# Head experts: up products on 64 rows each, issued for two units at a time

**Profiler page.** The page is one execution under the profiler, slowest core; times in us unless marked ns, Lnnn a source line. Parts: engine busy times, 40 slices in busy tenths (PEclk is TensorE's granted clock), DMA queues, the critical chain, the costliest instruction groups (busy, mean ns, idle before and its releaser), DMA issues.

```text
span 1645.8 us, 44836 instructions
## 1 busy us (share of the span) xinstructions
PE 1468.3 (89%) x18328; PEld 898.9 (55%) x18328; DVE 1098.0 (67%) x2798; ACT 1251.6 (76%) x1537; POOL 360.8 (22%) x280
## 2 busy tenths in 40 slices
PE   3455988998899999999999999998988999999996
PEld 2345978988545555555555555554434555555553
DVE  6997576676545657657565765665777787778763
ACT  0444435555899999999999999999965677767764
POOL 7541674030400201102020110000011222122222
PEclk9776999999999999999999999999999999999999
DMA  9502122532432444443244443325000000000000
GB/s 315 167 1 72 41 84 76 134 91 71 99 68 71 112 95 87 98 90 79 72 112 96 90 98 89 72 46 138 13 4 1 7 7 7 1 8 7 8 4 10
DMA packets 71949, 112.73 MB, mean 68 GB/s; under 512 B 14656, under 2 KB 56896, under 8 KB 71360
## 3 DMA queue, kind: packets, MB, share of 16 engines
q1 hardware_dynamic: 65600, 95.09, 23.5%
q0 software_dynamic: 6144, 14.76, 2.9%
HBM read 41.36 MB, written 18.35 MB: 36 GB/s over the span
## 4 chain that ended last, share of the span: by engine, by line
PE 41%; ACT 25%; issue 15%; DVE 8%; DMA 1%; DVEq 0%; POOL 0%; ACTq 0%; SPq 0%; POOLq 0%
ACT C_probs L2221 23%; PE C_ps_s L1422 7%; PE C_ps_s L1431 7%; PE C_ps_o L2112 4%; PE C_ps_s L865 4%; PE C_ps_s L852 3%; PE C_ps_o L1447 2%; PE C_ps_s L2097 2%; PE C_ps_p L1412 2%; PE C_ps_s L832 2%; PE C_ps_p L2054 1%; PE C_ps_s L821 1%; DVE C_den_t L2393 1%; ACT D_hidden L1510 1%; DVE D_gated L1650 1%
## 5 line engine op out<-in xcount | busy, mean ns | idle before, releaser
L2221 ACT ACTIVATE C_probs<-C_ps_s 128x1024 f32<-128x1024 f32 x832 | 767.9, 1100 | 13.1 <-PE C_ps_s L2097 12.8
L2112 PE MATMUL C_ps_o<-C_probs,C_values 128*16 128x256 f32 x6656 | 440.4, 382 | 1.9 <-DVE C_o_t L2389 1.2
L1510 ACT ACTIVATE D_hidden<-C_ps_s,D_b_up 128x1024 f32<-128x1024 f32 x256 | 275.5, 1114 | 133.1 <-PE C_ps_s L1422 132.9
L2097 PE MATMUL C_ps_s<-C_queries,C_keys 32*128 32x256 f32 x3328 | 211.7, 328 | 27.7 <-ACT C_probs L2221 26.0
L2112 PEld LDWEIGHTS C_ps_o<-C_probs,C_values 128*16 128x16 f32 x6656 | 154.2, 96 | 140.6 <-issue 5.2
L2097 PEld LDWEIGHTS C_ps_s<-C_queries,C_keys 32*128 32x128 f32 x3328 | 127.0, 183 | 158.0 <-ACT C_probs L2221 136.2
L2266 POOL TENSOR_TENSOR C_o_t<-C_o_t,C_den_t 128x512 f32<-128x512 f32 x32 | 46.8, 1462 | 675.6 <-DVE C_den_t L2393 675.6
L1422 PE MATMUL C_ps_s<-D_up_in,D_w_up_r 128*128 128x512 f32 x512 | 185.4, 443 | 2.1 <-ACT D_hidden L1510 2.1
L1525 POOL TENSOR_TENSOR D_gated<-D_gated,D_gated 128x1024 f32<-128x1024 f32 x32 | 76.3, 2383 | 322.3 <-DVE D_gated L1650 322.3
L1422 PEld LDWEIGHTS C_ps_s<-D_up_in,D_w_up_r 128*128 128x128 f32 x512 | 77.4, 190 | 110.6 <-ACT D_hidden L1510 88.2
L1431 PE MATMUL C_ps_s<-D_hidden,D_w_down 128*32 128x512 f32 x1024 | 137.0, 608 | 0.8 <-ACT D_hidden L1510 0.8
(11 more groups left out here) (311 smaller groups left out, 2222.1 us busy)
## 6 DMA issues: line engine op xcount, KB each, us to landing
C_keys<-C_k_hi SPq DMA_DIRECT2D x128, 200.1 KB, 4.2
C_ctx_t<-ctx_t_dram SPq DMA_DIRECT2D x16, 800.5 KB, 4.6
C_keys<-C_k_lo SPq DMA_DIRECT2D x64, 200.1 KB, 4.1
B_sorted_rows<-B_zeros SPq DMA_DIRECT2D x2, 2944.0 KB, 14.7
B_unit_in<-B_sorted_rows SPq DMA_DIRECT2D x46, 128.0 KB, 2.4
B_result_rows<-B_unit_out SPq DMA_DIRECT2D x46, 128.0 KB
C_queries<-C_q_hi SPq DMA_DIRECT2D x128, 32.0 KB, 2.2
B_w_up<-L_ffn_w_up_dram SPq DMA_DIRECT2D x1, 2304.0 KB
```

The source lines that it names most:

```text
L1510: nc.scalar.activation(hidden[:, u % RING, :, :], ps_u[u % 2][:], ACT.Gelu, bias=b_up[:, u % PAIRS:u % PAIRS + 1]).then_inc(s_hid, 1)
L2097: m = T.matmul(ps_s[bank(k, 2 * step + j // 2)][:, j % 2, i, :], keys[rows, parity, g, kt * P:(kt + 1) * P], queries[rows, parity, g, :], ...
L2112: m = T.matmul(ps_o[32 * j:32 * j + 2 * DK, g % 2, :], values[:, parity, kt, g * HG + j, :], probs[:, slot(parity, 2 * step + j // 2), j % ...
L2221: nc.scalar.activation(probs[:, slot(parity, n)], ps_s[bank(k, n)][:], ACT.Exp, scale=SCORE_SCALE1).then_inc(s_exp, 1)
```

**Timings so far.**

| what | before |
|---|---|
| median of three runs | 1656.99 us (1650.79 to 1658.23) |
| profiled execution, its own time | 1647.92 us |
| its span | 1645.8 us |
| busy share of the span: PE, ACT, DVE | 89%, 76%, 67% |
| 1400 to 1500 us: PE, ACT, DVE busy | 97.34, 70.39, 76.25 us |
| 1400 to 1500 us: granted TensorE clock | 1.00 |

**Reference program.**

```python
h = x @ Wm + bm
t = h.reshape(bs * L_ * H, HD)                 # H = 8 heads, HD = 16
w = jax.nn.softmax(t @ expert_emb, axis=-1)    # E = 16 experts
topw, topi = jax.lax.top_k(w, K)               # K = 2
hmid = jax.nn.gelu(jnp.einsum('td,edi->tei', t, W1) + b1, approximate=False)   # I = 64
eo = jnp.einsum('tei,eio->teo', hmid, W2) + b2
sel = jnp.take_along_axis(eo, topi[:, :, None], axis=1)
out = (sel * topw[:, :, None]).sum(axis=1).reshape(bs, L_, d) @ Wo + bo
```

**Change tried.** Each of a unit's two matmuls now reads the 64 rows of its own head, of the weights and of the input. The products of units u and u+1 are issued one after the other at even u, ahead of the other work of unit u; at odd u none are issued. In the first block units 0 and 1 are still issued by the stage before.

```diff
             for s in range(2):
-                m = T.matmul(ps_u[u % 2][:, s, :], w_up_r[:, s, pair, :], up_in[:, parity, hp, :],
+                rows = slice(64 * s, 64 * s + 64)
+                m = T.matmul(ps_u[u % 2][:, s, :], w_up_r[rows, s, pair, :], up_in[rows, parity, hp, :],
                              start=True, stop=True)
             m.then_inc(s_up, 1)
...
             for u in range(UNITS):
-                if not first or u >= 2:
+                if u % 2 == 0 and (not first or u >= 2):
                     up(k, parity, u)
+                    up(k, parity, u + 1)
                 if u in at:
                     n, (kind, arg) = at[u]
```

**Forecast.** TensorE was taken to pace the head experts, though not alone: VectorE fills half of each 6.22 us four-unit cycle. Gains of 36 x 0.4 = 14 us, plus a little at the ends, made 15 of 1657: 1642 us, range 1624 to 1659.

**Effect.** Slower: a run takes 1.4% more time than it did.

The kernel became slower: 1677.24 us (median of four runs, 1672.87 to 1681.33) against 1656.87 us before (1650.79 to 1658.23), a ratio of 1.0135 (95% interval 1.0109 to 1.0161; the two medians alone give 1.0123). The profiled execution after took 1681.33 us, its span 1679.2 us.

A forecast was written before the change was run, and what follows sets the result against it.

The forecast's parts named there:

- The two row halves overlap, about 0.65 us for a pair of units: Up products on TensorE: matmuls reading separate row halves overlap, an estimated 0.32 us a unit against 0.54 before.
- The strongest way to slower that was named: Up products: row halves do not overlap, a pair costs 1.1 us, 64 groups lose 55 us; slower in all given 0.14.
- Where VectorE takes a step of the choice behind the gating, no gain: Four-unit groups with a choice step after gating: VectorE's 2.54 us stays, and a 0.65 us pair replaces one 0.54 us unit.
- Where no such step follows, 0.4 us gained in each of 36 groups, 14 us in all: Groups without a choice step, about 4 of 8 in seven blocks, all 8 in the last: TensorE's 2.54 us becomes 2.14.
- ScalarE has room, and TensorE's wait for the gelu of the earlier unit just closes in time: ScalarE beside the paired up products: busy about 70 us in 100, its wait for the earlier unit just closes in time.

**Why the prediction was wrong.**

The forecast was 15 us faster, 1642 us; the kernel became 20 us slower, 1677.24 us, outside the range of 1624 to 1659 us.

The main cause: issuing units 8 and 9 back to back puts unit 9's up products ahead of all other work of unit 8, where they wait for a gelu that is queued behind the exponent on ScalarE. So TensorE stands still for 1.29 us or more in each of the seven blocks (of eight) in which ScalarE takes an exponent (9.5 us in all), and its granted clock then stands at 0.50 for about 3 to 7 us. With only that pair issued singly, the kernel took 1659.51 us, 1.0032 of before instead of 1.0135: 1.03 of the 1.35 per cent, some 17 us. With the wait left as it was but filled by repeated matmuls, it took 1667.22 us (1.0084).

The five blocks between ScalarE's second and seventh exponent, each with the same work, tell the parts apart. They took 267.49 us before and 285.43 after; with the wait filled 276.37, at a clock of 1.00; with units 8 and 9 issued singly 270.02. Per block that is 1.8 us of clock, 1.3 us of wait, and 0.5 us net over its groups. Over the whole kernel clock and wait come out about equal, 0.51 and 0.52 per cent, each with an uncertainty of some 0.3.

Step by step:

- *The two row halves overlap, about 0.65 us for a pair of units.* Right: 0.66 us after the change, and the up products' busy time went from 185.4 to 104.1 us. The strongest way to slower that was named, no overlap and 1712 us, did not happen; the one that did was not named.
- *Where VectorE takes a step of the choice behind the gating, no gain.* Right in kind: in the group looked at, the half from the gating to the second gate placement stayed at 2.54 us. The other half, from there to the next gating, where TensorE was to hold its time, grew from 3.68 to 3.88 us, half of it the pair (0.66 us, where one unit took 0.57), half the product behind it, which holds TensorE 0.66 instead of 0.55 us.
- *Where no such step follows, 0.4 us gained in each of 36 groups, 14 us in all.* Wrong, and with it went nearly the whole forecast gain. TensorE's work from the output products to the second gate placement was to take 2.14 us instead of 2.54; the timeline of such a group after the change gives 2.60 us:

```profile
1383.56 0.71 PE L1448 MATMUL C_ps_o<-D_wo,D_gated 128*128 128x128 f32 x4
1384.20 0.73 PE L1423 MATMUL C_ps_s<-D_up_in,D_w_up_r 64*128 64x512 f32 x4
1384.87 0.51 PE L1412 MATMUL C_ps_p<-D_gate_t,D_place_g 128*128 128x512 f32 x1
1385.21 0.61 PE L1448 MATMUL C_ps_o<-D_wo,D_gated 128*128 128x128 f32 x4
1386.16 0.50 PE L1412 MATMUL C_ps_p<-D_gate_t,D_place_g 128*128 128x512 f32 x1 [0.34 <-DVE D_gate L1582]
```

  The output products hold TensorE 0.64 us, not 0.36, since they stand straight behind the down products and no longer behind a unit's 128-row matmuls, under which their weights were loaded; and from one gate placement to the next it takes 1.29 us, not 1.13, the placement's own weight load uncovered too. The whole group took 6.27 us, against 6.17 before, and a group of the last block, where all eight were to gain, 5.85 against 5.73. The row halves alone, in the old order, gained nothing either: 1658.94 us, 1.0031 of before. The weight load (PEld) of a gate placement behind up products, before and then after:

```profile
1341.51 0.19 PEld L1412 LDWEIGHTS C_ps_p<-D_gate_t,D_place_g 128*128 128x128 f32 x1
...
1341.74 0.39 PE L1412 MATMUL C_ps_p<-D_gate_t,D_place_g 128*128 128x512 f32 x1
```

```profile
1359.04 0.19 PEld L1412 LDWEIGHTS C_ps_p<-D_gate_t,D_place_g 128*128 128x128 f32 x1 [0.36 <-issue]
1359.04 0.50 PE L1412 MATMUL C_ps_p<-D_gate_t,D_place_g 128*128 128x512 f32 x1
```

  It started 0.23 us ahead of its matmul before the change, and together with it after. The Trainium skill, "TensorEngine Tiling (Array Packing)", section "Tiling Modes", says that changing the tiling mode drains the engine. The trace agrees as far as the weight load goes, which no longer runs under the matmuls ahead.
- *ScalarE has room, and TensorE's wait for the gelu of the earlier unit just closes in time.* Wrong, and this is the step that turned the sign. It was read from ScalarE's average share (70 us in 100). It held everywhere but at the exponent: all seven waits of up products for a gelu after the change stand there. Between the gelus of units 6 and 7 ScalarE loads a table (1.28 us), takes the exponent (0.63 us) and loads the gelu's table again (1.28 us). Before, unit 9 was issued behind a gate placement and output products, and waited 0.24 us there; paired, it waits 1.29 us. Before, then after:

```profile
1330.04 0.73 PE L1422 MATMUL C_ps_s<-D_up_in,D_w_up_r 128*128 128x512 f32 x2 [0.24 <-ACT D_hidden L1510]
```

```profile
1343.44 0.79 PE L1423 MATMUL C_ps_s<-D_up_in,D_w_up_r 64*128 64x512 f32 x2 [1.29 <-ACT D_hidden L1512]
```

  The Trainium skill, "ScalarE: Activation LUTs", section "What ACT_TABLE_LOAD costs", puts a load at about 1283 ns, and a whole switch, with a drain, at about 2.66 us. The trace agrees on the load, at 1.28 us; the next gelu starts 1.30 us after its load began (1340.98 to 1342.28), and that measured figure is what counts here.
- *The clock* was not in the forecast; before the change it stood at 1.00 through the five blocks. It cost about half a per cent of the time, and in the five blocks it was the larger part, 9.06 us against 6.35 for the wait.

The pairing is what costs even apart from the exponent: alone, with all 128 rows read, it took 1685.87 us (1.0193), with seven of the eight groups of a block longer, one of them 6.67 instead of 6.22 us. It takes a unit's work out from under VectorE's copy between the two gate placements, and 0.35 us of that copy shows there as a wait of TensorE. The row halves gave part of that back.

Two things are left open. One is why the clock falls behind the wait in every block with the short up products and in only one of the five with the full ones. The other is the 0.3 per cent that remain with units 8 and 9 issued singly, 5 us. The profiled execution of that run was its slowest (1665.74 us), and its span is 17.8 us longer than that of before: 9.1 us of it ahead of the first exponent, 4.8 in the first block (68.8 us between the first two exponents against 64.0, at a mean clock of 0.88 against 0.97), 2.5 in the five blocks, 1.3 behind them. No run took these apart.

**What to carry to other kernels.**

Before moving an instruction ahead in an in-order queue, look up the longest thing its wait can hang on, once per round, rather than the average load of the engine that it waits for; the work that it jumps over was what covered that wait. A matmul shape that differs from its neighbours' is to be priced with the neighbours: the weight load behind it may come into the open. And a wait of a microsecond can cost as much in the clock behind it as in itself (here 9.06 and 6.35 us in five blocks); filling it with repeated work tells the two apart.

**What the runs showed of the hardware.**

After the change, idle times of TensorE of 0.70 and then 1.29 us were followed by 3 to 7 us at a granted clock of 0.50, in each of the six blocks behind the first that take an exponent. With the second one filled by eight more matmuls of 64 rows, up to 0.37 us, and also with units 8 and 9 issued singly, the first one stayed at 0.70 us and the clock at 1.00 in the same blocks. With 128-row up products nearly the same idle times (0.70 and 1.25 us) left it at 1.00 in four of five blocks. Two 64-row matmuls of 512 columns on separate halves hold TensorE for 0.43 us as a unit of its own and 0.33 us in a pair of units, against 0.54 to 0.57 us for two of 128 rows.
